# Third front: totals ahead of the last placing, ScalarE's blanks and TensorE's tables between the units, and the last FFN's first pair run in one go

## The chip, the cores and the metric

One core of a Trainium2 chip runs the kernel. The metric is device time in microseconds, measured over several executions and given as their median. A profile of one execution goes with it.

## The reference

The reference is a macaron block on x of 4 x 1024 tokens with 128 features: half an FFN, attention with a mixture of experts, and half an FFN again with the same weights as the first. The change lies where the mixture ends and in the last FFN.

```python
x = x + 0.5 * ffn(layernorm(x), ...)
x = x + attn(layernorm(x), ...)          # attention and mixture of experts
x = x + 0.5 * ffn(layernorm(x), ...)

def ffn(x, router_w, gate_up_w, down_w, shared_gate_w, shared_up_w, shared_down_w):
    logits = einsum('btc,ec->bte', x, router_w)              # 16 experts
    top_vals, top_idx = top_k(logits, 2)
    gates = sigmoid(top_vals)
    w_full = zeros((N, E)).at[arange(N)[:, None], sel].add(gw)
    gate, up = split(einsum('nc,ech->neh', xf, gate_up_w), 2)
    out_all = einsum('neh,ehc->nec', silu(gate) * up, down_w)
    moe = einsum('ne,nec->nc', w_full, out_all)
    shared = einsum(silu(x @ shared_gate.T) * (x @ shared_up.T), shared_down_w)
    return moe + shared
```

## The kernel before, in words

The program is a row of stages, each a block in which every engine has its own list of instructions, with a barrier of all engines between blocks: first front, rank, first FFN, attention, rank, mixture of experts (`moe_experts`), third front (`front_scatter`), last FFN (`ffn_scatter`), last sum (`last_sum`).

**The third front** works on 8 steps j of 4 x 128 tokens. VectorE adds the mixture's returned pairs and measures (`measure`), ScalarE normalises (L1796), TensorE turns the rows (`turn`, L1947) and multiplies by the router (`route`, L1955), VectorE chooses two experts for each token (`choose`). The choice gives `picks`, one-hot per expert and group, and `upto`, its running sum (L1882). TensorE's `place` adds both up over the partitions (L1967, L1968), and VectorE's `slots` makes of it the row of the table `expert_rows` in which a token stands (L1894 to L1897). GpSimd scatters the normalised rows there, 8 scatters of 128 rows a step (L1770), and is always some steps behind, since each has its fixed cost.

Each step also leaves work for the shared expert: a unit n is a gate product and an up product of 512 columns (L414, L416) with one of two pairs of PSUM banks, which ScalarE keeps by a Silu and a Copy (`keep`, L422, L424). `product` waits until unit n - 2 is kept. Units 0 to 15 follow the steps with a delay (`units_at`), so four of them stand behind the last placing.

After the last step the totals of the experts are known. TensorE computes them at L1984 behind unit 11 (it must wait until `place_ps` is read), VectorE copies them as `row_end` (L1904) and computes the table of tiles (`table`, L1904 to L1926), whose columns TensorE turns into rows (L1989 to L1991) behind unit 15. Behind the last row of each of the 16 experts a blank of 128 rows is written (`blank_rows`, L1738 and L1739): for each one the engine loads a register from `row_end`, then issues a DMA. SP does 11 of them (SYNC_BLANKS), ScalarE 5, behind its last unit. Both then wait for `tables_ready`, for all blanks and for all scatters (`rows_early`, L1746), and load the rows of pairs 0 and 1, one tile each (L381, L382). TensorE ends its list with 60 idle products, which only keep it busy (`idle_products`, L430).

**The last FFN** has 40 pairs of tiles of 128 rows. TensorE starts with 26 idle products. In round i it loads the experts' numbers of pair i into registers (L2057), transposes its rows (L2063), computes gate and up of pair i - 1 (L2070), transposes hid of pair i - 2 (L2078), computes the outputs of pair i - 3 (L2087) and, in three of four rounds, a part of the shared expert's down product (L392). ScalarE copies the transposed rows (L2109), applies Silu (L2116) and scales the outputs (L2125). VectorE multiplies gate and up (L2138), computes the rows' targets (L2143 to L2147) and copies the transposed hid (L2154); in rounds 1, 5, 9 and so on it multiplies the shared expert's parts of a step (L2158), and in rounds 6, 10 and so on it adds a step's product to x (L2163). GpSimd scatters both tiles of a pair to `ffn_pairs` (L2044). SP loads further rows into a ring of five. At the end the pairs are loaded back (L347), added (L355) and stored (L2184).

Of the kernel before, what the change touches and what calls it, by code (L numbers as in the profile page):

```python
# [18 lines left out]
P = 128  # L19
D = 128  # L20
BATCH = 4
# [33 lines left out]
ROW2 = D + 2  # L55

# [1630 lines left out]
def front_scatter(nc, core, tag, back, shared, expert_rows):  # L1687
# [9 lines left out]
    with Scope(nc, tag) as s, nc.Block(no_gpsimd_drain=True) as block:  # L1697
# [29 lines left out]
        totals_done, table_ready, table_turned = (s.sem(n) for n in ("totals_done", "table_ready", "table_turned"))  # L1727
# [57 lines left out]
        def _(act):  # L1785
# [32 lines left out]
            for i in range(S + 3):  # L1818
                lo, hi = units_at(i - 1)
                if i < S:  # L1820
                    normalise(i)
# [10 lines left out]
            blank_rows(act, SYNC_BLANKS, FFN_EXPERTS)  # L1832
# [3 lines left out]
        def _(vec):  # L1836
# [63 lines left out]
            def table():  # L1900

                rows = slice(0, tiles)
                vec.wait_ge(totals_done, 1)
                nc.vector.tensor_copy(row_end[:], place_ps[0:1, 0:FFN_EXPERTS]).then_inc(ends_ready, 1)  # L1904
                link(nc.vector.tensor_tensor(count[rows, :], place_ps[rows, 0:FFN_EXPERTS], core.c("expert_row")[rows, :], ALU.subtract))
# [33 lines left out]

        @block.tensor  # L1940
        def _(pe):
# [18 lines left out]
            def place(j):  # L1960
# [3 lines left out]
                if j >= 1:  # L1964
                    pe.wait_ge(place_read, j)
                out = place_ps[:, 0:FFN_EXPERTS * 2 * BATCH].rearrange("p (e g) -> p e g", e=FFN_EXPERTS)
# [19 lines left out]
            pe.wait_ge(table_ready, 1)  # L1986
            pe.wait_ge(turn_copied, S)
            ident = core.c("ident")[0:tiles, 0:tiles]
            nc.tensor.matmul(t_ps[0][0:1, 0:tiles], whose[0:tiles, :], ident, start=True, stop=True)  # L1989
            nc.tensor.matmul(t_ps[0][0:1, tiles:2 * tiles], block_of[0:tiles, :], ident, start=True, stop=True)  # L1990
            nc.tensor.matmul(t_ps[1][:, 0:tiles], filled_wide[0:tiles, :], ident, start=True, stop=True).then_inc(table_turned, 1)  # L1991
            idle_products(nc, core, place_ps, 60)

# [342 lines left out]
```

## Time and profile before

| what | us |
|---|---|
| median of 3 runs | 724.35 |
| lowest, highest run | 720.38, 727.23 |
| the profiled execution | 723.98 |
| its span, first to last instruction | 722.2 |
| TensorE busy, weight loads aside | 542.2 |
| GpSimd busy | 409.4 |
| VectorE busy | 383.1 |
| ScalarE busy | 298.5 |

Times of the trace count from the span's start. In it the third front ends and the last FFN begins between 562 and 600, and GpSimd's last scatter starts at 697.96. A share of busy time is an average over stages that have different limits, so the stretch in question is read by itself. In the rows, PE is TensorE's products and PEld its weight loads, DVE VectorE, ACT ScalarE, POOL GpSimd, SP SyncE; SPq and ACTq are DMA issues of these engines. A tile is named by its stage and name (`front_row_end`, `ffn_gu_ps`), `phase_rows` are the loaded rows of a pair. The time ahead of a row of a time line is its start, the next its duration.

### The profile page before, as it was taken

How to read it: one execution, taken by the hardware profiler on the slowest of the kernel's cores; microseconds unless marked ns; L12 is line 12 of the kernel's file. 1: busy time of each engine (PE TensorE's matmuls, PEld its weight loads, DVE VectorE, ACT ScalarE, POOL GpSimd, SP SyncE). 2: the span in 40 equal slices, each digit the busy share in tenths (PEclk: the TensorE clock that was granted, in tenths of full speed). 3: DMA queues.
4: the chain of work that ended last, by engine and by line, in shares of the span. 5: the costliest groups of instructions: out<-in, count | busy, mean ns of one | idle time of the engine just before them, and what ended most of it. 6: DMA issues, size and time to landing. Idle time of an engine off the chain costs nothing. (4 is left out here: it accounts for less than half of the span.)

```text
span 722.2 us, 11194 instructions
## 1 busy us (share of the span) xinstructions
PE 542.2 (75%) x3019; PEld 411.1 (57%) x3019; DVE 383.1 (53%) x1191; ACT 298.5 (41%) x758; POOL 409.4 (57%) x432
## 2 busy tenths in 40 slices
PE   3989789886054989998579988766667869999800
PEld 3834688874033777777356655545333458888700
DVE  5774434442237799875833333248873325556506
ACT  4745434443024467664013433213554315555400
POOL 5313777772777767110057777635777607777750
PEclk9999999999556699999779999978788999999955
DMA  7260446662111111024411112152111323333229
GB/s 228 75 193 23 110 122 166 164 161 71 44 46 47 40 45 45 15 88 135 87 33 49 52 52 53 44 190 89 52 52 53 97 62 105 102 108 106 80 70 319
DMA packets 69221, 66.28 MB, mean 92 GB/s; under 512 B 14405, under 2 KB 56522, under 8 KB 69162
## 3 DMA queue, kind: packets, MB, share of 16 engines
q1 hardware_dynamic: 56442, 40.99, 19.8%
q0 software_dynamic: 11712, 24.12, 12.0%
q8 instruction: 28, 0.46, 0.3%
q10 hardware_dynamic: 1008, 0.47, 0.2%
q14 instruction: 31, 0.25, 0.1%
HBM read 36.71 MB, written 28.82 MB: 91 GB/s over the span
## 5 line engine op out<-in xcount | busy, mean ns | idle before, releaser
L2044 POOL DMA_INDIRECT ffn_pairs<-ffn_out,ffn_target x79 | 78.7, 996 | 44.2 <-ACT ffn_out L2125 23.3
L866 POOL DMA_INDIRECT ffn_rows<-norm_rows,core_gather_id x79 | 78.0, 988 | 39.2 <-issue 22.9
L314 POOL DMA_INDIRECT attn_back<-ffn_out_rows,core_back_slot x64 | 64.0, 1001 | 31.7 <-issue 18.4
L1770 POOL DMA_INDIRECT expert_rows<-front_norm,front_slot_int x64 | 62.8, 981 | 26.2 <-issue 18.9
L1623 ACT ACTIVATE moe_hid<-moe_hid_ps,core_b 128x320 f32<-128x320 f32 x64 | 33.5, 527 | 52.3 <-PE moe_hid_ps L1601 51.7
L1531 POOL DMA_INDIRECT moe_rows<-moe_rows,core_gather_id x40 | 39.0, 974 | 25.0 <-POOLq L640 13.1
L963 DVE TENSOR_TENSOR ffn_hid<-ffn_gate,ffn_gu_ps 128x256 f32<-128x256 f32 (+1 forms) x40 | 16.7, 418 | 66.4 <-ACT ffn_gate L944 66.2
L1541 POOL DMA_INDIRECT moe_pairs<-moe_out,core_scatter_id x40 | 39.5, 986 | 16.5 <-issue 11.3
L2138 DVE TENSOR_TENSOR ffn_hid<-ffn_gate,ffn_gu_ps 128x256 f32<-128x256 f32 (+1 forms) x40 | 16.7, 417 | 52.5 <-ACT ffn_gate L2116 52.5
L894 PE MATMUL ffn_gu_ps<-core_gate_up,ffn_rows_t 128*128 x158 | 41.7, 387 | 0.0
L2070 PE MATMUL ffn_gu_ps<-core_gate_up,ffn_rows_t 128*128 x158 | 40.9, 381 | 0.0
L1587 PE MATMUL moe_out_ps<-moe_hid,core_moe_w 128*128 128x320 f32 x128 | 39.7, 457 | 0.0
L1601 PE MATMUL moe_hid_ps<-moe_rows_t,core_moe_w 128*128 128x320 f32 x128 | 38.8, 451 | 0.0
L392 PE MATMUL ffn_down_ps<-core_shared_down,phase_shared_gates 128*128 128x128 f32 x256 | 36.5, 276 | 0.0
L1121 POOL TENSOR_TENSOR attn_rms<-attn_sum_sq,core_const 128x4 f32<-128x4 f32 x8 | 9.3, 1158 | 47.5 <-ACT attn_square L1177 47.5
L1642 DVE TENSOR_SCALAR moe_out_t<-moe_out_ps,core_b 128x320 f32<-128x320 f32 x16 | 8.8, 551 | 48.4 <-PE moe_out_ps L1587 48.4
L326 DVE SCALAR_TENSOR_TENSOR core_x<-attn_back,core_gates,core_x 128x128 f32<-128x128 f32 x64 | 18.3, 347 | 28.3 <-DMA attn_back<-ffn_out_rows,core_back_slot 28.0
L392 PEld LDWEIGHTS ffn_down_ps<-core_shared_down,phase_shared_gates 128*128 128x128 f32 x256 | 32.6, 193 | 0.1
L2125 ACT ACTIVATE ffn_out<-ffn_out_ps,ffn_gate_of 128x128 f32<-128x128 f32 x79 | 24.8, 364 | 18.8 <-PE ffn_out_ps L2087 9.1
L1587 PEld LDWEIGHTS moe_out_ps<-moe_hid,core_moe_w 128*128 128x128 f32 x128 | 25.2, 202 | 10.0 <-issue 1.6
L1601 PEld LDWEIGHTS moe_hid_ps<-moe_rows_t,core_moe_w 128*128 128x128 f32 x128 | 24.9, 200 | 10.0 <-issue 2.0
L1404 PE MATMUL attn_qk_ps<-core_qkvg,attn_r_t 128*128 128x256 f32 x64 | 21.1, 461 | 11.8 <-DVE attn_sin_part L1251 11.0
(301 smaller groups left out, 1414.2 us busy)
## 6 DMA issues: line engine op xcount, KB each, us to landing
phase_rows<-expert_rows SPq DMA_DIRECT2D x77, 65.0 KB, 1.9
ffn_out_rows<-ffn_out SPq DMA_DIRECT2D x39, 128.0 KB, 2.2
core_moe_w<-in_w SPq DMA_DIRECT2D x8, 512.0 KB
moe_pairs<-core_zero SPq DMA_DIRECT2D x4, 1024.0 KB, 5.5
mixture_pair<-moe_pairs SPq DMA_DIRECT2D x8, 512.0 KB, 4.1
core_x<-in_x SPq DMA_DIRECT2D x8, 256.0 KB, 5.1
norm_rows<-front_norm SPq DMA_DIRECT2D x8, 256.0 KB, 2.4
core_gate_up<-in_gate_up SPq DMA_DIRECT2D x1, 2048.0 KB, 8.6
```

The source lines that it names most:

```text
L314: pool.indirect_dma_start(out=self.got[j % self.depth][:, k, b, :], out_offset=None, in_=self.rows, in_offset=bass.IndirectOffsetOnAxis(ap ...
L392: last = nc.tensor.matmul(down_ps[:, b * D:(b + 1) * D], hid[:, h, b * P:(b + 1) * P], core.shared_down[:, h, :], start=(h == 0), stop=(h ...
L866: pool.indirect_dma_start(out=rows[i % ring][:, h, :], out_offset=None, in_=core.norm_rows, in_offset=bass.IndirectOffsetOnAxis(ap=core.ga ...
L894: last = nc.tensor.matmul(gu_ps[q % 2][:, h, :], rows_t[q % 2][:, h * P:(h + 1) * P], core.gate_up[:, expert[2 * q + h], :], start=True, s ...
L1531: pool.indirect_dma_start(out=rows[e % 2][:, t, :], out_offset=None, in_=core.moe_rows, in_offset=bass.IndirectOffsetOnAxis(ap=core.gather ...
L1541: pool.indirect_dma_start(out=core.moe_pairs, out_offset=bass.IndirectOffsetOnAxis(ap=core.scatter_id[:, n:n + 1], axis=0), in_=out[e % 2] ...
L1587: last = nc.tensor.matmul(out_ps[h][:, 0:half], core.w2[:, e, c, :], hid[e % 2][:, c, h * half:(h + 1) * half], start=(c == 0), stop=(c == ...
L1601: nc.tensor.matmul(hid_ps[n % 4][:, 0:half], core.w1[:, e, c * P:(c + 1) * P], rows_t[e % 2][:, h * half:(h + 1) * half], start=True, stop ...
L1623: nc.scalar.activation(hid[e % 2][:, c, h * half:(h + 1) * half], hid_ps[n % 4][:, 0:half], ACT.Gelu, bias=core.b1[:, bias:bias + 1]).then ...
L1770: pool.indirect_dma_start(out=core.expert_rows, out_offset=bass.IndirectOffsetOnAxis(ap=slot_int[:, j, g:g + 1], axis=0), in_=norm[j % rin ...
L2044: pool.indirect_dma_start(out=core.ffn_pairs, out_offset=bass.IndirectOffsetOnAxis(ap=target[:, n:n + 1], axis=0), in_=out[q % deep][:, h, ...
L2070: last = nc.tensor.matmul(gu_ps[q % 2][:, h, :], rows_t[q % 2][:, h * P:(h + 1) * P], core.gate_up[:, expert[2 * q + h], :], start=True, s ...
```

## The change

It does four things.

1. The totals' product (`place_ps`, now in columns of their own, TOTALS) is issued inside `place` of the last step, ahead of the two placing products. It has no semaphore of its own; VectorE reads it behind its last `slots`. The wait of TensorE for `place_read` behind unit 11 goes.
2. ScalarE's five blanks stand as three ahead of its keeping of units 12 and 13 and two ahead of units 14 and 15. TensorE's three products of the tables stand ahead of unit 14.
3. The idle products become fewer: 70 to 62 at the start of the third front, 60 to 40 at its end, 26 to 12 at the start of the last FFN.
4. In the last FFN pair 0's outputs are computed and scaled in round 2, right behind the transposes of its hid, and VectorE copies these ahead of pair 1's product of gate and up. The first product of the shared expert's parts moves from the last FFN to the end of VectorE's list in the third front, and `shared_ready` counts one less.

```diff
+TOTALS = slice(2 * BATCH * FFN_EXPERTS, 2 * BATCH * FFN_EXPERTS + FFN_EXPERTS)
...
             for i in range(S + 3):
                 lo, hi = units_at(i - 1)
+                if i > S:
+
+                    blank_rows(act, *((SYNC_BLANKS, SYNC_BLANKS + 3) if i == S + 1 else (SYNC_BLANKS + 3, FFN_EXPERTS)))
...
-            blank_rows(act, SYNC_BLANKS, FFN_EXPERTS)
             rows_early(act, 1)
...
-                vec.wait_ge(totals_done, 1)
-                nc.vector.tensor_copy(row_end[:], place_ps[0:1, 0:FFN_EXPERTS]).then_inc(ends_ready, 1)
+                nc.vector.tensor_copy(row_end[:], place_ps[0:1, TOTALS]).then_inc(ends_ready, 1)
...
             table()
 
+            vec.wait_ge(units.kept, 2)
+            both = [part[:, 0:2, :] for part in shared]
+            nc.vector.tensor_tensor(both[0], both[0], both[1], ALU.mult)
...
+                if j == S - 1:
+                    nc.tensor.matmul(place_ps[0:tiles, TOTALS], core.ones16[:, 0:tiles], upto[j % 2][:, :, GROUPS - 1],
+                                     start=True, stop=True, skip_group_check=True)
...
-            idle_products(nc, core, units.gate_ps[0], 70)
+            def turn_tables():
...
+            idle_products(nc, core, units.gate_ps[0], 62)
             for i in range(S + 2):
+                if i == S + 1:
+                    turn_tables()
...
-                if i == S - 1:
-                    pe.wait_ge(place_read, S)
-                    nc.tensor.matmul(place_ps[0:tiles, 0:FFN_EXPERTS], core.ones16[:, 0:tiles], upto[(S - 1) % 2][:, :, GROUPS - 1],
-                                     start=True, stop=True).then_inc(totals_done, 1)
...
-            idle_products(nc, core, place_ps, 60)
+            idle_products(nc, core, place_ps, 40)
...
-            idle_products(nc, core, down_ps, 26)
+            idle_products(nc, core, down_ps, 12)
...
-                q = i - 3
-                if 0 <= q < PAIRS:
+                q = 0 if i == 2 else i - 3
+                if 0 <= q < PAIRS and i != 3:
                     pe.wait_ge(hid_copied, q + 1)
...
-                q = i - 3
-                if 0 <= q < PAIRS:
+                q = 0 if i == 2 else i - 3
+                if 0 <= q < PAIRS and i != 3:
                     act.wait_ge(out_done, q + 1)
...
             for i in range(PAIRS + 2):
+                if i == 2:
+                    copy_turned(0)
...
-                if i % 4 == 1 and i // 4 < SEQ_TILES:
+                if 1 <= i - 2 < PAIRS:
+                    copy_turned(i - 2)
+
+                if i % 4 == 1 and 1 <= i // 4 < SEQ_TILES:
```

How the instructions stand on three places (L414 and L416 of before are L416 and L418 after, and so on, since lines were added above).

TensorE around the last placing. `front_place_ps` takes the placing (128x128) and the totals (80x16), `front_gate_ps` and `front_up_ps` the products of a unit. Before:

```order
L1967 MATMUL front_place_ps<-front_upto,core_ones 128x128
L1968 MATMUL front_place_ps<-front_picks,core_const 128x128
L414 MATMUL front_gate_ps<-core_a,core_shared_gate 128x512
L416 MATMUL front_up_ps<-core_a,core_shared_up 128x512
L1984 MATMUL front_place_ps<-front_upto,core_ones 80x16
L414 MATMUL front_gate_ps<-core_a,core_shared_gate 128x512
L416 MATMUL front_up_ps<-core_a,core_shared_up 128x512
```
After:

```order
L1974 MATMUL front_place_ps<-front_upto,core_ones 80x16
L1977 MATMUL front_place_ps<-front_upto,core_ones 128x128
L1978 MATMUL front_place_ps<-front_picks,core_const 128x128
L416 MATMUL front_gate_ps<-core_a,core_shared_gate 128x512
L418 MATMUL front_up_ps<-core_a,core_shared_up 128x512
```
The totals' product has moved from behind unit 11, ahead of unit 12, to the place ahead of the last placing.

ScalarE at the end of the third front: its keeping of units (L422, L424; after L424, L426) and the issue of a blank, which is a load of a register from `row_end`, register arithmetic (ISA) and the DMA. Before, from the keeping of unit 15 on, the first of five blanks:

```order
L422 ACTIVATE phase_shared_gates<-front_gate_ps 128x512
L424 ACTIVATE core_moe_w<-front_up_ps 128x512
L1738 TENSOR_LOAD front_row_end
L1738 ISA x2
L1739 ISA
L1739 DMA expert_rows<-front_blank 128x130
```
After, from the third blank on:

```order
L1740 TENSOR_LOAD front_row_end
L1740 ISA x2
L1741 ISA
L1741 DMA expert_rows<-front_blank 128x130
L424 ACTIVATE phase_shared_gates<-front_gate_ps 128x512
L426 ACTIVATE core_moe_w<-front_up_ps 128x512
L424 ACTIVATE phase_shared_gates<-front_gate_ps 128x512
L426 ACTIVATE core_moe_w<-front_up_ps 128x512
L1740 TENSOR_LOAD front_row_end
L1740 ISA x2
L1741 ISA
L1741 DMA expert_rows<-front_blank 128x130
```
Three blanks now stand ahead of units 12 and 13 and two behind these, ahead of units 14 and 15; then come the loads of the rows.

TensorE in round 2 of the last FFN, from the transposes of pair 0's hid on. Before:

```order
L2078 MATMUL ffn_ht_ps<-core_const,ffn_hid 128x128 x2
L2057 TENSOR_LOAD core_expert_ids
L2057 ISA x2
L2057 TENSOR_LOAD core_expert_ids
L2057 ISA x2
L2063 MATMUL ffn_t_ps<-core_const,phase_rows 128x128 x2
```
After:

```order
L2089 MATMUL ffn_ht_ps<-core_const,ffn_hid 128x128 x2
L2098 ISA
L2098 MATMUL ffn_out_ps<-core_down,ffn_hid_t 128x128
L2098 ISA
L2098 MATMUL ffn_out_ps<-core_down,ffn_hid_t 128x128
L2068 TENSOR_LOAD core_expert_ids
L2068 ISA x2
L2068 TENSOR_LOAD core_expert_ids
L2068 ISA x2
L2074 MATMUL ffn_t_ps<-core_const,phase_rows 128x128 x2
```
Pair 0's outputs (`ffn_out_ps`) have moved in between, ahead of the register loads and transposes of pair 3; in the next round they are gone.

## Rows read from the trace of the kernel before

**Rows 1.** page, parts 5 and 6 (us to landing)
```profile
L2044 POOL DMA_INDIRECT ffn_pairs<-ffn_out,ffn_target x79 | 78.7, 996 | 44.2 <-ACT ffn_out L2125 23.3
...
phase_rows<-expert_rows SPq DMA_DIRECT2D x77, 65.0 KB, 1.9
```

**Rows 2.** time line of GpSimd: start us, us, instruction [idle before]
```profile
596.27 0.95 POOL L2044 DMA_INDIRECT ffn_pairs<-ffn_out,ffn_target  x1 [20.24 <-ACT ffn_out L2125]
...
598.99 0.96 POOL L2044 DMA_INDIRECT ffn_pairs<-ffn_out,ffn_target  x1 [0.50 <-issue]
...
697.96 0.95 POOL L2044 DMA_INDIRECT ffn_pairs<-ffn_out,ffn_target  x1 [0.30 <-issue]
```

**Rows 3.** chain that ended last, one piece: start us, us, what
```profile
697.96 2.25 DMA ffn_pairs<-ffn_out,ffn_target
```

**Rows 4.** time line of the joint, engine by engine (SPq, ACTq: DMA issues)
```profile
565.52 0.60 ACT L424 ACTIVATE core_moe_w<-front_up_ps 128x512 f32<-128x512 f32 x1 [1.11 <-PE front_up_ps L416]
...
573.03 0.60 ACT L424 ACTIVATE core_moe_w<-front_up_ps 128x512 f32<-128x512 f32 x1 [0.26 <-PE front_up_ps L416]
...
573.93 5.17 ACTq L1739 DMA_DIRECT2D expert_rows<-front_blank  x5
...
582.08 1.50 ACTq L382 DMA_DIRECT2D phase_rows<-expert_rows  x2
...
565.63 0.16 DVE L1904 CAST front_row_end<-front_place_ps 1x16 int32<-1x16 f32 x1 [2.12 <-PE front_place_ps L1984]
...
573.78 0.23 DVE L1923 TENSOR_SCALAR core_tile_block<-front_t 1x80 int32<-1x80 f32 x1 [5.10 <-PE front_t L1991]
...
566.84 11.83 SPq L1739 DMA_DIRECT2D expert_rows<-front_blank  x11
...
575.08 0.96 POOL L1770 DMA_INDIRECT expert_rows<-front_norm,front_slot_int  x1 [0.30 <-issue]
```

**Rows 5.** waits of SP in 570 to 590: us in total, times, longest
```profile
SPq L1746 <- DMA expert_rows<-front_blank: 2.5, 1, 2.5
```

**Rows 6.** landings of the blanks' DMAs (L1739), 560 to 590
```profile
DMA to landing us min/median/max: 2.1/2.6/3.2
```

**Rows 7.** landings of the scatters (L1770), 560 to 600
```profile
DMA to landing us min/median/max: 2.3/2.9/3.6
```

**Rows 8.** time line of TensorE at the joint
```profile
562.26 0.24 PE L1967 MATMUL front_place_ps<-front_upto,core_ones 128*128 128x128 f16 x1 [2.33 <-DVE front_upto L1882]
...
584.16 4.33 PE L430 MATMUL ffn_down_ps<-core_const,core_ones 128*128 128x256 f16 x26 [3.87 <-PEq L1697]
...
588.33 0.38 PE L2063 MATMUL ffn_t_ps<-core_const,phase_rows 128*128 128x128 f32 x2
...
592.14 0.38 PE L2078 MATMUL ffn_ht_ps<-core_const,ffn_hid 128*128 128x128 f32 x2
...
592.90 0.41 PE L2063 MATMUL ffn_t_ps<-core_const,phase_rows 128*128 128x128 f32 x2 [0.38 <-issue]
...
594.23 0.61 PE L2087 MATMUL ffn_out_ps<-core_down,ffn_hid_t 128*128 x4
...
596.96 0.61 PE L2087 MATMUL ffn_out_ps<-core_down,ffn_hid_t 128*128 x4
```

**Rows 9.** time line of VectorE: the copy of pair 0's transposed hid
```profile
593.48 0.41 DVE L2154 COPY ffn_hid_t<-ffn_ht_ps 128x256 f32<-128x256 f32 x1
```

**Rows 10.** windows: PE, PEld, DVE, ACT, POOL busy; PEclk, DMA, GB/s
```profile
564.00:566.00 2.00, 2.00 (x4) 0.74 (x3) 0.34 (x3) 0.89 (x2) 1.63 (x2) 0.50 0.20 65
585.00:586.00 1.00, 1.00 (x6) 0.73 (x5) 0.00 (x0) 0.00 (x0) 0.00 (x0) 0.50 0.21 49
587.00:588.00 1.00, 1.00 (x12) 0.88 (x10) 0.00 (x0) 0.00 (x0) 0.00 (x0) 1.00 0.30 66
589.00:590.00 1.00, 0.73 (x5) 0.71 (x6) 0.00 (x0) 0.41 (x2) 0.00 (x0) 1.00 0.27 53
```

**Rows 11.** TensorE's register loads (L2057): duration ns min/median/max
```profile
L2057 PEldq TENSOR_LOAD <-core_expert_ids x79: 293/300/470, 585.8 to 680.8; - x79
```

More of the change, by code:

```diff
@@ L1726, in front_scatter @@
             s.sem(n) for n in ("picked", "placed", "place_read", "slots_ready", "tanh_done"))
-        totals_done, table_ready, table_turned = (s.sem(n) for n in ("totals_done", "table_ready", "table_turned"))
+        table_ready, table_turned = (s.sem(n) for n in ("table_ready", "table_turned"))
         row_end = s.sb("row_end", [1, FFN_EXPERTS], I32)
@@ L1902, in table @@
                 rows = slice(0, tiles)
-                vec.wait_ge(totals_done, 1)
-                nc.vector.tensor_copy(row_end[:], place_ps[0:1, 0:FFN_EXPERTS]).then_inc(ends_ready, 1)
-                link(nc.vector.tensor_tensor(count[rows, :], place_ps[rows, 0:FFN_EXPERTS], core.c("expert_row")[rows, :], ALU.subtract))
+                nc.vector.tensor_copy(row_end[:], place_ps[0:1, TOTALS]).then_inc(ends_ready, 1)
+                link(nc.vector.tensor_tensor(count[rows, :], place_ps[rows, TOTALS], core.c("expert_row")[rows, :], ALU.subtract))
                 link(nc.vector.tensor_scalar(rounded[rows, :], count[rows, :], float(P - 1), None, ALU.add))
@@ L1968, in place @@
                 nc.tensor.matmul(out, core.const16[:, 0:P], picks[j % 2][:, :, 1:], start=False, stop=True).then_inc(placed, 1)
-            idle_products(nc, core, units.gate_ps[0], 70)
+            def turn_tables():
+                pe.wait_ge(table_ready, 1)
+                pe.wait_ge(turn_copied, S)
+                ident = core.c("ident")[0:tiles, 0:tiles]
+                nc.tensor.matmul(t_ps[0][0:1, 0:tiles], whose[0:tiles, :], ident, start=True, stop=True)
+                nc.tensor.matmul(t_ps[0][0:1, tiles:2 * tiles], block_of[0:tiles, :], ident, start=True, stop=True)
+                nc.tensor.matmul(t_ps[1][:, 0:tiles], filled_wide[0:tiles, :], ident, start=True, stop=True).then_inc(table_turned, 1)
+            idle_products(nc, core, units.gate_ps[0], 62)
             for i in range(S + 2):
+                if i == S + 1:
+                    turn_tables()
                 if i < S:
@@ L2092, in _ @@
                 if i >= 3 and j < SEQ_TILES and part < len(DOWN_PARTS):
-                    if part == 0:
-                        pe.wait_ge(shared_ready, j + 1)
-                        if j >= 1:
-                            pe.wait_ge(x_updated, j)
+                    if part == 0 and j >= 1:
+                        pe.wait_ge(shared_ready, j)
+                        pe.wait_ge(x_updated, j)
                     last = shared_down_of(nc, core, shared[0][:, 2 * j:2 * j + 2, :], down_ps, DOWN_PARTS[part])
@@ L2130, in _, with copy_turned @@
         def _(vec):
+            def copy_turned(q):
+                vec.wait_ge(hid_turned, q + 1)
+                if q >= 2:
+                    vec.wait_ge(out_done, q - 1)
+                nc.vector.tensor_copy(hid_t[q % 2][:, 0:width(q) * P], ht_ps[q % 2][:, 0:width(q) * P]).then_inc(hid_copied, 1)
             for i in range(PAIRS + 2):
+                if i == 2:
+                    copy_turned(0)
                 q = i - 1
```

12 lines of the change are left out of this document (removed).

## The prediction

> **What bounds the kernel now.** I read, in this order, the page, the chain of waits at the end, the time line around the joint of the last two stages, the landings of the DMAs there, and the granted clock.
>
> The last FFN is paced by GpSimd. Its 79 scatters of L2044 take 996 ns each [rows 1]. The first two start at 596.27 and 1.26 us later, the third at 598.99, the last at 697.96 [rows 2]: (697.96 - 598.99) / 76 = 1.30 us from one to the next, which is an issue of 0.96, 0.30 between, and three issues of nearly 2 us. The reader is to see that the third had 0.50 idle before it, and that the others have the 0.30 that stands between any two. The chain of the end leads from the landing of the last one [rows 3] to the loads of the pairs and the last sums. So from pair 1 on, the last FFN is 77 scatters and a tail, whatever TensorE does, and what a change at the joint is worth is read at one point: the scatter at 598.99, the first of pair 1.
>
> What leads to it? The rows of pair 0 are loaded at 582.08 [rows 4]. They can't start before all blanks have landed: SP waits 2.5 us for one [rows 5]. ScalarE starts its five blanks at 573.93, 0.9 behind the start of its last copy of the units (573.03), and issues them for 5.17 us; SP's eleven run from 566.84 for 11.83 us [rows 4]. Less the 0.34 of the last issue itself, ScalarE's last starts at 578.8, SP's at 578.3. A blank lands 2.1 to 3.2 us after its start, median 2.6 [rows 6]. TensorE's block begins 2.08 us behind the loads (584.16), with 26 idle products of 4.33 us, and the first transpose stands at 588.33 [rows 8]. A load lands in 1.9 us [rows 1], so the rows lie ready from 584 on and wait for the products. Two things are in series: the blanks, then the idle products.
>
> **The head start of the totals (gain 2.4 us).** VectorE copies `row_end` at 565.63 after 2.12 idle for the totals of L1984 [rows 4], which stand behind unit 11 on TensorE; its last slot cast had ended at 563.5. After, the totals stand ahead of the placing in TensorE's row, so `row_end` follows the cast at 563.55, 2.1 us earlier. The extra matmul has 16 columns and costs the placing at most 0.1 us, for which GpSimd's backlog of scatters has time. SP then starts its first blank at 564.75 and its last at 576.2, which lands at 578.3 to 579.4. ScalarE's five no longer come last: three follow its copy of unit 11 (565.52, [rows 4]), the first 0.9 behind it and each of the others 1.2 later ((5.17 - 0.34) / 4), so they are issued by 569.2; units 12 and 13 are kept, and two more go out by 572.9. That is 3 us ahead of SP's last.
>
> What is late next is a tie. The last scatter of this stage starts at 575.08 [rows 4] and lands 2.3 to 3.6 later [rows 7], at 577.4 to 578.7, and nothing here moves it. I take 578.9 for the last landing of either. From the last landing to the load it takes a register load: 578.8 and 2.6 are 581.4, and the load stands at 582.08, so 0.7 with rounding. Loads at 579.65 instead of 582.08 are 2.4 us earlier. The ends: 0.5 (only ScalarE's lag behind SP goes) and 3.0 (the shortest landings).
>
> The Trainium skill, in "DMA: Bandwidth & Descriptors", section "Issuing engines are not separate DMA queues", speaks against this part: DMAs of all issuing engines interleave on the same 16 DMA engines, and issuing from several saves only the sequencer's time, usually small beside the transfer. By that the gain would be near 0. The trace disagrees: eleven issues take 11.83 us and their landings of 2.6 overlap, so the issue is the long part, and the term stands.
>
> **TensorE, ScalarE and VectorE at the end of the front (cost 0).** The blanks hold ScalarE for 3.4 and 2.3 us in between, and TensorE has two banks for the units: unit 14 waits until unit 12 is kept, at about 570.1. By the same durations the units end about 1 us later than now (574). The three products of the tables, now behind unit 15, come after unit 13, near 569.6; the table was ready 5.10 us ahead of 573.78, at 568.7 [rows 4], and is now at 566.6. The 40 products end near 578.5. The cover of all this is the wait for the last blank and scatter until 578.9; without it the 1 us would count. VectorE's product of the first shared units moves into that time too.
>
> **26 to 12 idle products (gain 1.9 us).** In 585 to 586 the granted clock is 0.50, the lower of its two levels (1.2 GHz), with 6 products in the microsecond; in 587 to 588 it is 1.00 (2.4 GHz) with 12 [rows 10]. TensorE had stood for 3.87 us before [rows 8]. After, it stands from 578.5 to 579.65 + 2.08 = 581.75, 3.2 us, so I expect the lower level again. Twelve products then take some 2.4 us at 0.2 each, and the first transpose is at 584.15, 4.2 us earlier, of which 2.4 is the loads'. The rows land by 581.7. The slow stretch ran from 584.16 to about 587, 2.8 us; what remains of that (0.4, up to 1.0) falls on the pairs now and costs about half: 0.3 with its margin. The ends of the cut: 1.0 (most of the slow stretch is paid by the pairs) and 3.0 (the clock doesn't fall; 12 x 0.11 = 1.3).
>
> The Trainium skill says in "TensorE: Matmul & The Clock Gate", section "What's actually happening", that the slow start is a budget of time and no number of matmuls. The rows agree: the level changes near 587 in mid-row of equal products. By that rule alone, 14 products fewer save the 11 fast ones and what of 3 slow ones isn't paid later: estimate 1.5 to 1.8.
>
> **Pair 0 straight through (cost 1.0 us).** Its output product moves from 594.23 to behind the products of 592.14, ahead of the transposes of pair 3 (592.90, [rows 8]). Pair 0's hid is transposed by 592.14 + 0.38 = 592.52, VectorE's copy takes 0.41 [rows 9] and no longer stands behind the next hid product, so the outputs start at about 593.05 and take 0.45. Queued behind this wait on TensorE are pair 3's two register loads, each 0.30 us [rows 11] and about as much for the arithmetic behind it, some 1.3 in all; now they run beside the gate and up products, and 0.38 of them shows as idle time ahead of 592.90. So pair 3's transposes come near 594.5 instead of 592.90. The next round has no output product (0.45) and no wait for its copy (0.15): 1.0 of delay is left at 596.96, where pair 1's outputs start [rows 8]. Pair 0's scatters start 1.1 us earlier after its first transpose, but GpSimd then waits for pair 1. The ends: 0 and 1.8.
>
> **The sum.** Pair 1's first scatter stands at 598.99; minus 2.4, minus 1.9, plus 0.3, plus 1.0 is 3.0 earlier, 596.0. All behind it runs as before. The profiled execution took 723.98 us (the span of 722.2 and 1.8 around it): 723.98 - 3.0 = 721.0. Its own time is within 0.4 us of the median of the three runs, 724.35, which lie between 720.38 and 727.23, so I leave the base. A measurement of this kernel can tell about 1%, 7 us, from no change.
>
> **The rivals.**
> 1. The clock stays at its upper level, as TensorE stands for 3.2 us and not 3.87. The products take 1.3 instead of 2.4, and nothing falls on the pairs: 721.0 - 1.1 - 0.3 = 719.6. Against it: after a stand of only 2.33 us at 562.26 [rows 8] the clock was at 0.50 in 564 to 566 [rows 10]. 14%.
> 2. The straight pair does feed GpSimd: if pair 1 were ready in time, the scatters would run on from pair 0, 1.1 earlier and without the gap of 0.2, and the cost of 1.0 is gone: 721.0 - 1.0 - 1.1 - 0.2 = 718.7. Against it: pair 1's outputs lie two rounds behind pair 0's [rows 8]. 8%.
> 3. The change doesn't do what it says: the row loads gain 0.5 and not 2.4, as SP's issues and their landings stretch under ScalarE's blanks and GpSimd's scatters, which now overlap all of them: 721.0 + 1.9 = 722.9. 12%.
> 4. Slower. TensorE starts the pairs at 1.2 GHz and doesn't get out of it, since it waits between the products of a pair, where 26 idle ones ran without a gap. A pair has some 2.2 us of products (0.87 of gate and up from 592.90 on, and four groups of 0.2 to 0.45, [rows 8]), which double to 4.4 at the lower level [rows 10], against GpSimd's 2.53: each such pair loses 1.9. It decides from the second pair on; three pairs make 721.0 + 5.7 = 726.7. Against it: in 589 to 590, with 0.73 us busy, the clock held at 1.00 [rows 10]. 6%.
>
> **How the numbers follow.** My own case has 60%. Its terms span from 0.5 + 1.0 - 1.8 = -0.3 to 3.0 + 3.0 = 6.0 of gain, 718.0 to 724.3. With the spread of the runs beside it I take 717.5 to 725.0, which holds rivals 1 to 3 and leaves out the fourth. Nearly all of it lies within 1%; faster by more needs rival 1 or 2 and a lucky run, slower the fourth and an unlucky one: 0.09, 0.88, 0.03.
>
> **What would show it.** In the new profile: `row_end` right behind the last slot cast; SP's last blank starting near 576.2 and ScalarE's by 573; row loads near 579.7; idle products of 2.4 us at a granted clock of 0.50; first transpose near 584.2; the fourth pair of transposes 6.2 us behind it instead of 4.6; pair 1's first scatter near 596.0, 11.8 us behind the first transpose instead of 10.7, with a hole of 1 to 3 us ahead of it; then 77 scatters without a hole. The forecast is wrong if the loads start before 578.5 or after 581.5, if GpSimd waits again after pair 2, or if the clock is still low behind 588.

## The result, and the profile after

The changed kernel took 719.08 us in the median of 18 runs (712.5 to 723.18), the kernel before 723.71 of 18 (719.41 to 727.23). The ratio is 0.9945, with a 95% interval of 0.9924 to 0.9966: 4.0 us faster, 2.5 to 5.5. The two medians by themselves lie 4.6 us apart. The profiled execution took 721.51 (span 719.7). One of all the runs in this document, 725.33 us of `e11_loads_ahead`, counts as slow (over 1.5% above the fastest of its kernel) and is left out of its ratio.

The joint, engine by engine (time line, the answer to [rows 4]):

```profile
563.26 0.60 ACT L426 ACTIVATE core_moe_w<-front_up_ps 128x512 f32<-128x512 f32 x1 [1.08 <-PE front_up_ps L418]
...
564.16 2.82 ACTq L1741 DMA_DIRECT2D expert_rows<-front_blank  x3
...
567.88 0.37 ACTq L1741 DMA_DIRECT2D expert_rows<-front_blank  x1
...
569.27 0.34 ACTq L1741 DMA_DIRECT2D expert_rows<-front_blank  x1
...
577.96 1.50 ACTq L384 DMA_DIRECT2D phase_rows<-expert_rows  x2
...
560.75 0.16 DVE L1907 CAST front_row_end<-front_place_ps 1x16 int32<-1x16 f32 x1
...
567.44 0.23 DVE L1926 TENSOR_SCALAR core_tile_block<-front_t 1x80 int32<-1x80 f32 x1 [3.44 <-PE front_t L1987]
...
561.95 12.10 SPq L1741 DMA_DIRECT2D expert_rows<-front_blank  x11
...
573.30 0.96 POOL L1772 DMA_INDIRECT expert_rows<-front_norm,front_slot_int  x1 [0.30 <-issue]
```

`row_end` now follows the slot cast, SP's eleven blanks run from 561.95, and ScalarE's five go out in three groups of 3, 1 and 1 issues until 569.6, long ahead of SP's last (561.95 + 12.10 - 0.34 = 573.7). The last scatter stands at 573.30 and not 575.08: between executions this place moves by itself (570.3 to 575.1 in fourteen profiles), so below every place is counted from the start of that last scatter. The loads are at 577.96, which is +4.66, where they were at +7.00. That is 2.3 us earlier by the last scatter and 4.1 by the clock of the trace, of which 1.8 is the place of the last scatter itself.

SP's wait ahead of the loads (answer to [rows 5]), and the scatters' landings (answer to [rows 7]):

```profile
SPq L1748 <- DMA expert_rows<-front_norm,front_slot_int: 3.0, 1, 3.0
```
```profile
DMA to landing us min/median/max: 2.3/3.3/5.1
```

The wait is now for a scatter and not for a blank, and the longest landing is 5.1 instead of 3.6; the last scatter, which ends the wait, landed at +3.9. TensorE, as in [rows 8], GpSimd, as in [rows 2], and the clock, as in [rows 10]:

```profile
580.02 2.65 PE L432 MATMUL ffn_down_ps<-core_const,core_ones 128*128 128x256 f16 x12 [3.80 <-PEq L1699]
...
582.47 0.64 PE L2074 MATMUL ffn_t_ps<-core_const,phase_rows 128*128 128x128 f32 x2
...
586.46 0.38 PE L2089 MATMUL ffn_ht_ps<-core_const,ffn_hid 128*128 128x128 f32 x2
...
587.44 0.71 PE L2098 MATMUL ffn_out_ps<-core_down,ffn_hid_t 128*128 x4 [0.60 <-DVE ffn_hid_t L2147]
...
588.99 0.41 PE L2074 MATMUL ffn_t_ps<-core_const,phase_rows 128*128 128x128 f32 x2 [0.83 <-issue]
...
592.15 0.61 PE L2098 MATMUL ffn_out_ps<-core_down,ffn_hid_t 128*128 x4
```
```profile
589.58 0.96 POOL L2055 DMA_INDIRECT ffn_pairs<-ffn_out,ffn_target  x1 [15.33 <-ACT ffn_out L2135]
...
594.18 0.96 POOL L2055 DMA_INDIRECT ffn_pairs<-ffn_out,ffn_target  x1 [2.37 <-ACT ffn_out L2135]
...
597.02 1.43 POOL L2055 DMA_INDIRECT ffn_pairs<-ffn_out,ffn_target  x1 [0.63 <-issue]
...
694.61 0.96 POOL L2055 DMA_INDIRECT ffn_pairs<-ffn_out,ffn_target  x1 [0.30 <-issue]
```
```profile
581.00:582.00 1.00, 1.00 (x6) 0.73 (x5) 0.00 (x0) 0.00 (x0) 0.00 (x0) 0.50 0.22 58
584.00:586.00 2.00, 1.60 (x9) 1.15 (x8) 0.57 (x4) 0.97 (x3) 0.00 (x0) 1.00 0.25 62
569.30:571.30 2.00, 2.00 (x6) 0.81 (x6) 0.20 (x1) 1.39 (x3) 1.48 (x2) 1.00 0.79 139
```

Twelve products at the lower level, first transpose at +9.17 (+13.25 before), a wait of 0.60 for the copied hid, and 0.83 idle ahead of pair 3's transposes (588.99). Pair 1's first scatter is at +20.88 instead of +23.91, with a hole of 2.37 ahead of it. That is 3.0 us. The spans differ by 2.5, and that adds up: -1.8 for the place of the last scatter, -3.0 at the joint, +0.6 in pair 2 (597.02 has 0.63 idle ahead instead of 0.30, and takes 1.43 instead of the 1.10 of before), +0.9 for one scatter more of nearly 2 us (four instead of three), +0.8 in the last loads and sums. The first and the last two terms differ from one execution to the next.

### The profile page after: what moved, and what is told of

The parts are those of the page before. It is cut to its first block and busy times, and to the rows that moved or that the text cites. A ratio compares the mean times of both kernels' runs of the same rounds, so it can differ in the third digit from the quotient of the medians.

```text
span 719.7 us, 11109 instructions
## 1 busy us (share of the span) xinstructions
PE 537.8 (75%) x2977; PEld 406.7 (57%) x2977; DVE 383.2 (53%) x1191; ACT 297.3 (41%) x758; POOL 412.9 (57%) x432
## 5 line engine op out<-in xcount | busy, mean ns | idle before, releaser
L868 POOL DMA_INDIRECT ffn_rows<-norm_rows,core_gather_id x79 | 79.9, 1012 | 39.1 <-issue 22.5
L1589 PE MATMUL moe_out_ps<-moe_hid,core_moe_w 128*128 128x320 f32 x128 | 38.1, 443 | 0.0
L1603 PE MATMUL moe_hid_ps<-moe_rows_t,core_moe_w 128*128 128x320 f32 x128 | 37.0, 433 | 0.4 <-ACT moe_hid L1625 0.4
L357 DVE TENSOR_TENSOR core_x<-core_x,mixture_pair 128x512 f32<-128x512 f32 x24 | 16.6, 692 | 24.7 <-DMA mixture_pair<-ffn_pairs 20.8
```

The costliest lines, as they stand in the source:

```text
L868: pool.indirect_dma_start(out=rows[i % ring][:, h, :], out_offset=None, in_=core.norm_rows, in_offset=bass.IndirectOffsetOnAxis(ap=core.ga ...
L1589: last = nc.tensor.matmul(out_ps[h][:, 0:half], core.w2[:, e, c, :], hid[e % 2][:, c, h * half:(h + 1) * half], start=(c == 0), stop=(c == ...
L1603: nc.tensor.matmul(hid_ps[n % 4][:, 0:half], core.w1[:, e, c * P:(c + 1) * P], rows_t[e % 2][:, h * half:(h + 1) * half], start=True, stop ...
```

## The experiments

One run of a kernel varies by 4 us and more to either side, so these times, 12 runs each (18 for the changed kernel, six for `e8_bridge70`), hold to about 0.27% (2 us) and single microseconds are read from the places. Each row of places is one execution, and these vary too: the changed kernel, e1, e2, e7 and e11 have the same third front, and their loads stand at +3.99 to +5.65. A difference of places below some 1.5 us in the column of the loads shows nothing by itself; the stretches behind the loads (block to first transpose, first transpose to pair 1) repeat better. In the table, "block" is the start of TensorE's idle products in the last FFN, T0 the first transpose, "pair 1" its first scatter.

| kernel | loads | block | clock at the joint | T0 | pair 1 | pair 1 less block | ratio, interval |
|---|---|---|---|---|---|---|---|
| before | 7.00 | 9.09 | 0.50 | 13.25 | 23.91 | 14.8 | 1 |
| changed | 4.66 | 6.73 | 0.50 | 9.17 | 20.88 | 14.2 | 0.9945 (0.9924 to 0.9966) |
| e1_no_straight | 5.65 | 7.73 | 0.50 | 10.24 | 21.07 | 13.3 | 0.9938 (0.9910 to 0.9965) |
| e2_products26 | 4.02 | 6.09 | 1.00 | 8.92 | 20.55 | 14.5 | 0.9969 (0.9938 to 0.9999) |
| e3_front_only | 3.87 | 5.93 | 1.00 | 8.77 | 19.37 | 13.4 | 0.9930 (0.9904 to 0.9957) |
| e4_totals_only | 6.44 | 8.53 | 0.50 | 14.03 | 24.83 | 16.3 | 0.9981 (0.9954 to 1.0008) |
| e5_blanks_only | 5.32 | 7.40 | 0.50 | 11.91 | 22.53 | 15.1 | 0.9953 (0.9929 to 0.9978) |
| e6_cut12_only | 6.89 | 8.97 | 0.50 | 11.48 | 22.45 | 13.5 | 0.9961 (0.9936 to 0.9985) |
| e7_products0 | 4.86 | none | 0.50 | 8.29 | 20.92 | | 0.9931 (0.9903 to 0.9958) |
| e8_bridge70 | 3.32 | 5.63 | 1.00 | 6.99 | 19.00 | 13.4 | 0.9918 (0.9890 to 0.9946) |
| e9_sync9 | 3.08 | 5.52 | 0.50 | 7.88 | 19.60 | 14.1 | 0.9956 (0.9928 to 0.9984) |
| e10_bridge_no_straight | 4.33 | 6.40 | 1.00 | 7.77 | 19.05 | 12.7 | 0.9924 (0.9896 to 0.9953) |
| e11_loads_ahead | 3.99 | 6.06 | 1.00 | 7.45 | 18.30 | 12.2 | 0.9927 (0.9898 to 0.9956) |
| e12_combined | 5.42 | 7.86 | 1.00 | 9.25 | 20.22 | 12.4 | 0.9943 (0.9918 to 0.9968) |

**Totals alone, blanks alone, both.** `e3_front_only` has all moves of the third front and the idle products and pair 0 of before. `e4_totals_only` takes back ScalarE's blanks and the tables:

```diff
-                if i > S:
-
-                    blank_rows(act, *((SYNC_BLANKS, SYNC_BLANKS + 3) if i == S + 1 else (SYNC_BLANKS + 3, FFN_EXPERTS)))
...
+            blank_rows(act, SYNC_BLANKS, FFN_EXPERTS)
             rows_early(act, 1)
```

`e5_blanks_only` takes back the totals instead:

```diff
-                if j == S - 1:
-                    nc.tensor.matmul(place_ps[0:tiles, TOTALS], ...
...
+                if i == S - 1:
+                    pe.wait_ge(place_read, S)
+                    nc.tensor.matmul(place_ps[0:tiles, TOTALS], ...).then_inc(totals_done, 1)
```

> Only the moves in the third front (totals ahead, ScalarE's blanks and the tables between the units, the shared product of step 0 there); 70, 60 and 26 idle products and pair 0 as before. Theory: row loads at +4.7 instead of +7.0, first transpose at +10.9, pair 1's first scatter at +21.6 instead of +23.9; 2.3 us under before, ratio 0.997. Rival (the loads are bound by the scatters' landing anyway and the gain came from the products): loads at +6.5 or later, ratio 1.000.

> As the one before, but ScalarE's five blanks and TensorE's tables stay behind the last unit; only the totals are ahead. Theory (two queues of blanks in parallel, the later one counts): SP's last blank starts 2.1 us earlier, ScalarE's last where it was, so row loads at +6.5 to +7.0 and a gain of 0 to 0.5 us. Rival (the totals are the term, as the prediction put it): loads at +4.7 and the full 2.3 us.

> The other half: ScalarE's blanks in two groups between the units and the tables ahead of unit 14, but the totals behind unit 11 as before, and idle products and pair 0 as before. Theory: SP's last blank starts where it did, so row loads at +6.5 (ScalarE only followed it by 0.5) and a gain of 0.5 us; with the run on the totals alone that shows that the 2.3 us need both. Rival: loads at +4.7, ScalarE's blanks were the whole term.

Time lines of ScalarE and SP, totals only, then blanks only:

```profile
570.70 5.05 ACTq L1741 DMA_DIRECT2D expert_rows<-front_blank  x5
...
578.63 1.45 ACTq L384 DMA_DIRECT2D phase_rows<-expert_rows  x2
...
561.86 11.98 SPq L1741 DMA_DIRECT2D expert_rows<-front_blank  x11
```
```profile
568.79 0.34 ACTq L1741 DMA_DIRECT2D expert_rows<-front_blank  x1
...
578.27 1.49 ACTq L384 DMA_DIRECT2D phase_rows<-expert_rows  x2
...
563.73 11.87 SPq L1741 DMA_DIRECT2D expert_rows<-front_blank  x11
```

With the totals alone ScalarE's last blank starts at 575.4, and SP waits 3.9 us for a blank as before: 0.6 gained. With the blanks alone SP's eleven end late (575.3), its last one lands in 2.3 us, and the loads stand 1.7 earlier, where 0.5 was expected. But 1.0 of the 1.7 is not the edit's: SP's first blank stood at -9.2 from the last scatter in this run and at -8.2 before, with the totals behind unit 11 in both. From SP's first blank the loads are 14.5 us away and were 15.2, which is 0.7. In both runs SP waited for a blank of the queue that had not been moved. With both moved it waited for a scatter in six of eight profiles, and for one of its own blanks in two (1.9 us in `e7_products0`, 2.5 in `e10_bridge_no_straight`): a tie. So each half moves one of two queues, and neither has the whole. Both together gave 3.1 in `e3_front_only` and 2.3 in the changed kernel. `e3_front_only` gained more than expected for a second reason: the clock stayed at 1.00, and 26 products took 2.8 us to T0. In `e4_totals_only` pair 1 is later than before (+24.83) though the loads are earlier: the clock rose only 5.9 us behind the start of the block (2.8 before), so 26 products took 5.5 us to T0. Why it stayed low for longer there, no run shows.

**Idle products.** `e2_products26` and `e7_products0` change one line of the changed kernel (the first edit, the second), `e6_cut12_only` one of the kernel before (the third):

```diff
-            idle_products(nc, core, down_ps, 12)
+            idle_products(nc, core, down_ps, 26)
...
-            idle_products(nc, core, down_ps, 12)
+            idle_products(nc, core, down_ps, 0)
...
-            idle_products(nc, core, down_ps, 26)
+            idle_products(nc, core, down_ps, 12)
```

> The changed kernel, with 26 idle products instead of 12 at the start of the last FFN. Theory (the products are in the path): TensorE's block starts at +6.7 as now, the first transpose comes at +11.0 instead of +9.2, pair 1's first scatter at +22.6 instead of +20.9, the time 1.7 us above the changed kernel. Rival (the slow stretch has only moved onto the pairs): pair 1's first scatter within 0.4 us of +20.9, as the pairs then run at the upper level from the start, and the same time.

> The kernel before, with 12 instead of 26 idle products at the start of the last FFN and nothing else. Theory: row loads at +7.0, first transpose at +11.5 instead of +13.3, pair 1's first scatter at +22.3 instead of +23.9, 1.6 us under before. Rival: the slow stretch moves onto the pairs, +23.5 or later.

> The changed kernel with no idle product at the start of the last FFN. Theory: the first transpose waits for the rows, 2.0 behind the loads, so it comes near +6.8 and runs at the granted clock of 0.50; the slow stretch of up to 3.4 us lies on pairs 0 and 1 and costs them up to 1.5 us, so pair 1's first scatter comes at +19.3 to +20.3, ahead of the +20.9 of 12 products. Rival (TensorE doesn't get out of the lower level with the waits of the first pairs): the clock stays at 0.50 for 7 us or more and pair 1's first scatter is at +21.5 or later, the time above the changed kernel's.

Time line of TensorE in the changed kernel with 26, then with none:

```profile
581.06 3.00 PE L432 MATMUL ffn_down_ps<-core_const,core_ones 128*128 128x256 f16 x26 [3.56 <-PEq L1699]
...
583.89 0.38 PE L2074 MATMUL ffn_t_ps<-core_const,phase_rows 128*128 128x128 f32 x2
```
```profile
580.53 0.69 PE L2074 MATMUL ffn_t_ps<-core_const,phase_rows 128*128 128x128 f32 x2 [5.07 <-issue]
...
581.97 0.66 PE L2074 MATMUL ffn_t_ps<-core_const,phase_rows 128*128 128x128 f32 x2 [0.75 <-ACT ffn_rows_t L2119]
```

On the kernel before, the cut alone brought pair 1 from 14.8 to 13.5 behind the block, 1.3 (1.6 expected), with the clock low in both; the other runs with 26 products and a low clock have 15.1 (`e5_blanks_only`) and 16.3 (`e4_totals_only`). With 26 in the changed kernel the clock happened to stay up, so 2.83 us of products stand where 12 took 2.44 in the slow one: there the comparison was not of like with like, and T0 came at +8.9 and not at +11.0. The medians differ in the direction expected (0.9969 against 0.9945), within their intervals. With none, T0 is 8.29 and not 6.8: the register loads of pair 0, which the products had covered, come after the barrier, the clock was at 0.50 until +12.5, and pair 1 is at +20.92, the same as with 12 and later than the 19.3 to 20.3 expected.

On top of the front's moves the cuts were worth much less. `e3_front_only` keeps 60 products ahead of the barrier and 26 behind it: TensorE stood for 1.31 us, the clock held, and pair 1 came 13.4 behind the block. `e1_no_straight` (below) has 40 and 12, and the same moves and the same pair 0: TensorE stood for 5.17, the clock fell, and it was 13.3. So at the low level nearly all of what 14 products less behind the barrier give was lost again, and with fewer products ahead of the barrier TensorE stands longer before the block. With the clock up in both, 12 instead of 26 gave 0.8 (`e10_bridge_no_straight`, 12.7).

**The bridge.** `e8_bridge70` keeps TensorE busy until the barrier:

```diff
-            idle_products(nc, core, place_ps, 40)
+            idle_products(nc, core, place_ps, 70)
```

> The changed kernel with 70 instead of 40 idle products at the end of the third front, so that TensorE hardly stands between the blocks (they end near +6.3, the block starts at +6.7). Theory: the granted clock stays at 1.00 over the joint, the 12 products take 1.35 instead of 2.6, first transpose at +8.0, pair 1's first scatter at +19.6; 1.2 us under the changed kernel. Rival: the level falls anyway or the end of TensorE's list comes late and holds the barrier, no gain or a loss.

Time line of TensorE:

```profile
577.53 1.47 PE L432 MATMUL ffn_down_ps<-core_const,core_ones 128*128 128x256 f16 x12 [0.44 <-PEq L1699]
...
578.89 0.44 PE L2074 MATMUL ffn_t_ps<-core_const,phase_rows 128*128 128x128 f32 x2
...
580.45 0.41 PE L2074 MATMUL ffn_t_ps<-core_const,phase_rows 128*128 128x128 f32 x2 [1.12 <-ACT ffn_rows_t L2119]
```

TensorE stands for 0.44 us, the clock holds, and the 12 products last 1.36 to the first transpose (2.44 in the changed kernel). From block to pair 1 it takes 13.4 instead of 14.2: 0.8 and not the 1.1 of the products, since the second pair of transposes now comes 1.56 behind the first (1.20 in the changed kernel), as pair 1's register loads have less cover.

**Pair 0 straight through.** `e1_no_straight` takes it back (TensorE's part shown first; ScalarE's and VectorE's alike); `e11_loads_ahead` leaves it and reads pair 3's registers ahead of the wait, in a function `read_experts` (shown second, without the function):

```diff
-                q = 0 if i == 2 else i - 3
-                if 0 <= q < PAIRS and i != 3:
+                q = i - 3
+                if 0 <= q < PAIRS:
                     pe.wait_ge(hid_copied, q + 1)
...
+                    if i != 3:
+                        read_experts(i)
...
+                if i == 2:
+                    read_experts(3)
                 q = 0 if i == 2 else i - 3
```

> The changed kernel, with pair 0's outputs back in round 3 (the moved product of the shared expert stays). Places are counted from the start of the third front's last scatter. Theory (the straight pair costs): row loads at +4.7 and first transpose at +9.2 as in the changed kernel; pair 1's first scatter 10.7 behind the first transpose instead of 11.7, so at +19.9 instead of +20.9, and no wait of GpSimd for pair 2 (0.3 in the changed kernel); the time 1.0 to 1.4 us below the changed kernel, ratio to before 0.993. Rival (the straight pair pays for itself): pair 1's first scatter at +20.9 or later, and a time no lower than the changed kernel's.

> The changed kernel, with pair 3's two register loads on TensorE ahead of the wait for pair 0's copied hid instead of behind it; nothing else. Theory (the cost of the straight pair is what is queued behind its wait): the fourth pair of transposes stands 5.8 behind the first instead of 6.5, pair 1's first scatter 11.0 to 11.2 behind it instead of 11.7. Rival (the output products and the wait themselves cost it): 11.6 or more, as the register loads take their time wherever they stand.

Time line of TensorE, first without the straight pair, then with the loads ahead:

```profile
579.96 2.72 PE L432 MATMUL ffn_down_ps<-core_const,core_ones 128*128 128x256 f16 x12 [5.17 <-PEq L1699]
...
582.47 0.63 PE L2074 MATMUL ffn_t_ps<-core_const,phase_rows 128*128 128x128 f32 x2
...
587.27 0.41 PE L2074 MATMUL ffn_t_ps<-core_const,phase_rows 128*128 128x128 f32 x2 [0.39 <-issue]
```
```profile
578.86 0.44 PE L2078 MATMUL ffn_t_ps<-core_const,phase_rows 128*128 128x128 f32 x2
...
584.08 0.71 PE L2104 MATMUL ffn_out_ps<-core_down,ffn_hid_t 128*128 x4 [0.61 <-DVE ffn_hid_t L2153]
...
584.63 0.38 PE L2078 MATMUL ffn_t_ps<-core_const,phase_rows 128*128 128x128 f32 x2
```

Without it pair 3's transposes stand 4.8 behind the first (6.5 in the changed kernel) and pair 1's scatter 10.8 (11.7), with no second wait in pair 2. From block to pair 1 it is 13.3 against 14.2 at the lower clock, and 13.4 against 14.5 (`e3_front_only`, `e2_products26`) at the upper, both with 26 products; with 12 and the clock up it is 13.4 against 12.7 (`e8_bridge70`, `e10_bridge_no_straight`). The straight pair costs 0.7 to 1.0, and 0.6 more in pair 2: in all seven profiles with it the first scatter of pair 2 has 0.5 to 0.7 idle ahead and 1.73 to 1.75 us go by to the next one, in the seven without it 0.30 and 1.40. The longer scatter is half of the 0.6, and what makes it longer isn't known. Its absolute place (+21.07) missed, since in that run the loads came at +5.65. With the register loads ahead, the outputs run into the transposes without a gap (584.08, 584.63), and pair 1's scatter is 10.85 behind T0. From block to pair 1 it takes 12.2 us, 1.1 less than `e8_bridge70`, which also has 12 products and the clock up, and 0.4 less than the same without the straight pair (`e10_bridge_no_straight`). So at pair 1 the cost was what stood queued behind the wait. The 0.6 of pair 2 stayed.

**Nine blanks on SP.** `e9_sync9` gives ScalarE two more:

```diff
-SYNC_BLANKS = 11
+SYNC_BLANKS = 9
```

> The changed kernel, with 9 blanks on SP and 7 on ScalarE (three and four between the units) instead of 11 and 5. Theory (a tie: SP's last blank and the last scatter's landing come together): SP's last blank starts 2.2 us earlier, near -1.9, and lands before the last scatter in every case, yet the row loads stay 0.8 behind the last scatter's landing, at +4.0 to +4.8, so the gain is 0 to 0.5 us. Rival (SP's blanks are what the loads wait for): loads 2 us earlier, at +2.6.

SP's last blank started at -3.3, ScalarE's at -2.7, and SP then waited 5.1 us for a scatter, so the scatter it was; but by the loads' place this one landed some 2.3 after its start, and the loads stood at +3.08, below the range given (+4.0 to +4.8) and nearer the rival's +2.6. It isn't evidence for the rival, since with SP's blanks as in the changed kernel `e8_bridge70` has +3.32. The time (0.9956) shows no gain.

**Edits together.** `e10_bridge_no_straight` joins those of the bridge and of `e1_no_straight`. `e12_combined` joins those of `e9_sync9` and `e11_loads_ahead` with a bridge of 65:

```diff
-            idle_products(nc, core, place_ps, 40)
+            idle_products(nc, core, place_ps, 65)
```

> The changed kernel, with 70 instead of 40 idle products at the end of the third front and pair 0's outputs back in round 3. Theory (the two terms add): granted clock 1.00 over the joint and 12 products in 1.36; from the row loads to pair 1's first scatter 14.7 us, against 15.7 with the bridge alone, 15.4 without the straight pair alone, 16.2 in the changed kernel and 16.9 before; ratio to before 0.991. Rival (with products this few, TensorE's register loads or the rows are late and set the start): 15.4 or more, no better than either alone.

> The changed kernel with three edits together: 9 blanks on SP and 7 on ScalarE, 65 instead of 40 idle products at the end of the third front, and pair 3's register loads ahead of the wait for pair 0's hid. Theory (the terms add): row loads at +3.1, granted clock 1.00 over the joint, first transpose at +6.8, pair 1's first scatter at +17.8 instead of +20.9; 2.5 to 3 us under the changed kernel, ratio to before 0.990. Rival (ScalarE's longer second group holds the units and TensorE's list, and the barrier): block start at +6.5 or later and no gain over the changed kernel.

TensorE of `e10_bridge_no_straight`:

```profile
580.64 1.47 PE L432 MATMUL ffn_down_ps<-core_const,core_ones 128*128 128x256 f16 x12 [0.98 <-PEq L1699]
...
582.01 0.43 PE L2074 MATMUL ffn_t_ps<-core_const,phase_rows 128*128 128x128 f32 x2
...
585.39 0.44 PE L2074 MATMUL ffn_t_ps<-core_const,phase_rows 128*128 128x128 f32 x2 [0.56 <-DMA phase_rows<-expert_rows]
```

From loads to pair 1 it took 14.7 us, as expected, and the next bound shows: the third pair's transposes wait 0.56 for the rows' DMA. In `e12_combined` the part behind the block was as short (12.4), but the loads came at +5.42 instead of +3.1, and block and time (+7.86, 0.9943) are those that its rival had named. Not by the rival's mechanism: TensorE's list had ended at +6.1, 1.8 ahead of the block. The landings of the blanks and of the scatters there, what SP waited for, and, of windows of 2 us laid end to end, the one in which the DMA share (the last but one number) is highest, in that kernel and in the kernel before; that of the changed kernel stands above, 0.79:

```profile
DMA to landing us min/median/max: 1.8/3.6/5.0
```
```profile
DMA to landing us min/median/max: 2.3/4.1/5.2
```
```profile
SPq L1748 <- DMA expert_rows<-front_norm,front_slot_int: 4.9, 1, 4.9
```
```profile
568.30:570.30 2.00, 2.00 (x14) 1.31 (x13) 0.00 (x0) 0.80 (x2) 1.43 (x2) 1.00 0.89 169
```
```profile
575.10:577.10 2.00, 2.00 (x21) 1.78 (x19) 0.00 (x0) 0.00 (x0) 0.93 (x1) 1.00 0.57 168
```

With sixteen blanks and the scatters in fewer microseconds the DMA engines are busy up to 0.89, and a blank takes up to 5.0 us to land. The profiles that trace these landings agree: the last eight scatters landed in a median of 2.9 to 3.2 us where ScalarE's blanks stand behind its last unit (before, e4, e6), and of 4.3 to 4.6 where they stand between the units (changed, e3, e5, e7, e12). What held the loads of `e12_combined`, though, was the very last scatter, landed at +4.64, while the last blank had landed at +4.26. The last scatter took 3.6, 4.4 and 5.0 us in the first group and 3.1 to 4.6 in the second, so the edits aren't shown to have made that landing longer: why the loads were late in this run stays open. It also ran on another chip than the rest of the experiments. No version was shown to be faster than the changed kernel: the best ratios, 0.9918, 0.9924 and 0.9927, have intervals that overlap its own.

## Why the prediction was right

It gave 721.0 us where 719.08 was measured, and a gain of 3.0 us where the ratio gives 4.0 (2.5 to 5.5), inside the range and within 1%. The joint itself moved by 3.0. The path was as described (blanks and scatters, then idle products, then GpSimd from pair 1 on), and most signs came: `row_end` behind the slot cast, 2.44 us of products at 0.50, pair 1's scatter 11.7 behind the first transpose with a hole of 2.37. Two didn't. The loads stood at 577.96, earlier than the 578.5 that was to mean a wrong forecast; 1.8 us of their 4.1 are the last scatter's own place, of which the prediction says "nothing here moves it", but which moves from one execution to the next. And the 77 scatters had a second hole, ahead of pair 2. That the sum fits the joint to 0.1 us is in part luck, by what follows.

- **Head start of the totals, 2.4.** Measured 2.34 in these two profiles. With the same two third fronts the loads stood at +3.99 to +5.65 (five profiles) and at +7.00 and +6.89 (before, `e6_cut12_only`), so the term is 1.2 to 3.0 and its close fit is luck. The tie of blank and scatter was there: the wait ended on a scatter, landed at +3.9 (3.8 taken). But the totals are only half of the term: alone they gave 0.6, with SP waiting for a blank of ScalarE's. The Trainium skill, in "DMA: Bandwidth & Descriptors", section "Issuing engines are not separate DMA queues", says that what several engines start interleaves on the same 16 DMA engines, and that starting from several saves only the sequencer's time, usually small. The prediction set this aside too surely. The issue was the long part before (1.15 us from one blank to the next, landings of 2.6 that overlap), and moving it paid. But with ScalarE's blanks among SP's the last eight scatters landed in a median of 4.3 us instead of 3.1.
- **Cost 0 at the end of the front.** The last of the tables was written at 567.7, 10 us before the loads, and TensorE's last unit ended at 571.9, 6 us ahead of them. Right.
- **Products, 1.9.** From block to T0 4.17 became 2.44: 1.7, at a clock of 0.50 as forecast, after a stand of 3.8 us (3.2 forecast). That the level would be low was given too firmly: rival 1 came true in `e2_products26` and `e11_loads_ahead`, whose code up to the block is the changed kernel's. And the 1.9 is counted from a joint at which the clock falls. The front's moves with the old 60 products kept it up (`e3_front_only`), and compared with that the cuts gave 0.1 at pair 1. What the cut from 60 to 40 takes away stood in no term.
- **Slow stretch on the pairs, 0.3 of cost.** The first two transposes took 0.64 instead of 0.38 and the second pair came 0.25 later; right in size.
- **Pair 0 straight, 1.0 of cost.** 0.7 to 1.0 at pair 1, with the mechanism as described: pair 3's transposes 6.5 behind the first (6.2 forecast). The step that missed is "All behind it runs as before": pair 2 came later by more than pair 1, and GpSimd waited again for it, 0.3 us, and its scatter then took 0.3 longer. The term was some 1.5 and not 1.0.
- **Rivals.** The first didn't occur in the profile of the changed kernel. The second (the straight pair feeds GpSimd) is refuted by the hole of 2.37 us. The third has its landings (4.3 for 3.1) but not its price: the last scatter landed in 3.9 us, and the loads gained more than 0.5 in each of the five profiles. The fourth didn't occur, and even without idle products the clock was up again at +12.5.

Why the ratio gives 4.0 when the joint's places give 2.4 to 3.0 is not settled; its interval reaches down to 2.5.

## What to carry to other kernels

Where two engines each issue part of what a third waits for, moving one part leaves the wait on the other: move both, then look at the landings, which were longer where the issues were denser. Idle products that only fill a wait can still be worth keeping: 70 instead of 40 kept the clock up over the joint and gave 0.8 us at pair 1, though the times don't separate the two. Count what is queued behind a new wait on an in-order engine, register loads included, and put what doesn't depend on it ahead of it. Where a later stage is paced by one engine from its second item on, bringing the first item forward was worth nothing here, and cost 0.7 to 1.0 us until the register loads behind its wait were moved.

## What the runs showed of the hardware

- The places of single executions differ by more than the change: the third front's last scatter started between 570.3 and 575.1 us in fourteen profiles whose code up to the end of that front is nearly the same.
- TensorE's granted clock at the joint was 1.00 in all four kernels where it stood for 0.4 to 1.8 us before the block, and 0.50 in the three where it stood for 5.1 to 5.4. Between 2.7 and 3.9 it was either: 0.50 after 2.69, 3.54, 3.65, 3.80 and 3.87, but 1.00 after 3.56 and 3.66. In this stretch a forecast of the level from the length of the stand isn't possible. Up to the first transpose, 12 idle products took 1.4 us at the upper level and 2.3 to 2.5 where it was low, 26 took 2.8 and 4.2 to 5.5.
- A blank of 65 KB landed in 2.6 us in the median (3.2 at most) where the busiest 2 us of the DMA engines had a share of 0.57, and in 3.6 (5.0 at most) where they had 0.89; two profiles, so no more than a sign.
- On TensorE a register load for an expert's number took 0.30 us and its arithmetic 0.15, and the next followed 0.64 behind it; two of them behind a semaphore wait left the engine idle for 0.83 us (ahead of 588.99), and with both moved ahead of that wait it had no idle time there.
